# Attention stage: one rotation of two PSUM banks for all spare uses, at most three maximum steps a group, 65-column V sums, and two of three low-part subtractions on GpSimd

**Profiler page.** The page is one execution under the profiler, slowest core; times in us unless marked ns, Lnnn a source line. Parts: engine busy times, 40 slices in busy tenths (PEclk is TensorE's granted clock), DMA queues, the critical chain, the costliest instruction groups (busy, mean ns, idle before and its releaser), DMA issues.

```text
span 5921.8 us, 107952 instructions; the slowest of 8 cores (5907.4 to 5921.8 us)
## 1 busy us (share of the span) xinstructions
PE 5002.5 (84%) x38359; PEld 2733.8 (46%) x38946; DVE 3610.9 (61%) x5002; ACT 2797.7 (47%) x3271; POOL 1338.1 (23%) x890
## 2 busy tenths in 40 slices
PE   5999888777777777777777777777999999999999
PEld 2444444334444444444444444445444444444444
DVE  5444677567777777777777777776224555555554
ACT  3333211127777777777777777777101222222222
POOL 0000111114444443444333433434100000000000
PEclk9999999899999999999999999999999999999999
DMA  6787778750221211222101111101542111111111
GB/s 207 177 178 168 171 180 182 147 121 4 46 48 41 48 31 26 48 47 41 44 10 43 44 37 44 30 23 44 196 162 70 58 43 54 47 43 58 43 49 38
DMA packets 237478, 457.50 MB, mean 77 GB/s; under 512 B 84032, under 2 KB 145600, under 8 KB 236960
## 3 DMA queue, kind: packets, MB, share of 16 engines
q1 hardware_dynamic: 200288, 319.98, 21.1%
q0 software_dynamic: 36672, 130.57, 9.2%
HBM read 320.06 MB, written 130.29 MB: 76 GB/s over the span
## 4 chain that ended last, share of the span: by engine, by line
PE 64%; DVE 11%; issue 11%; DMA 6%; ACT 5%; SPq 2%; DVEq 0%; ACTq 0%; POOL 0%; POOLq 0%
PE MX L770 8%; PE bk L1267 7%; PE bk L1258 7%; PE bk L1253 7%; PE SB L809 6%; PE SB L808 6%; DVE mx L776 5%; DMA v_s<-vst 3%; PE CX L834 3%; PE CX L843 2%; PE pq L457 2%; PE pq L459 2%; PE pq L458 2%; PE bk L1132 2%; PE bk L1133 2%
## 5 line engine op out<-in xcount | busy, mean ns | idle before, releaser
L776 DVE TENSOR_REDUCE mx<-MX 128x1 f32<-128x512 f32 x2048 | 1357.4, 687 | 256.5 <-PE MX L770 225.0
L920 POOL TENSOR_TENSOR el<-ef,eh 128x1024 bf16<-128x1024 f32 x512 | 1093.2, 2135 | 1701.7 <-ACT ef L907 1464.5
L904 ACT ACTIVATE eh<-SB 128x1024 bf16<-128x1024 f32 x1024 | 1061.4, 1037 | 746.2 <-PE SB L809 671.7
L770 PE MATMUL MX<-KA,QB 128*128 128x512 bf16 x1893 | 737.6, 390 | 595.7 <-DVE mx L776 557.2
L907 ACT ACTIVATE ef<-SB 128x1024 f32<-128x1024 f32 x1024 | 1059.3, 1035 | 0.0
L913 DVE TENSOR_TENSOR el<-ef,eh 128x1024 bf16<-128x1024 f32 x512 | 647.0, 1264 | 559.6 <-PE MX L770 238.4
L808 PE MATMUL SB<-QA,KA 128*128 128x512 bf16 x1868 | 727.4, 389 | 50.0 <-DVE mx L776 25.6
L809 PE MATMUL SB<-QB,KB 128*128 128x512 bf16 x1924 | 747.1, 388 | 16.8 <-ACT ef L907 7.2
L770 PEld LDWEIGHTS MX<-KA,QB 128*128 128x128 bf16 x2048 | 201.9, 99 | 864.5 <-issue 770.6
L834 PE MATMUL CX<-vt,eh 128*128 128x129 bf16 x6144 | 588.5, 220 | 0.0
L1258 PE MATMUL bk<-wu,xqT 128*128 128x512 fp8e4 x2048 | 483.8, 379 | 2.2 <-DVE hh L1347 2.2
(11 more groups left out here) (150 smaller groups left out, 6128.8 us busy)
## 6 DMA issues: line engine op xcount, KB each, us to landing
wst<-wg POOLq DMA_DIRECT2D x64, 512.0 KB, 7.2
qk_s<-stg SPq DMA_DIRECT2D x256, 128.0 KB
wst<-wu POOLq DMA_DIRECT2D x64, 512.0 KB, 7.4
wst<-wd POOLq DMA_DIRECT2D x64, 512.0 KB, 6.6
v_s<-vst SPq DMA_DIRECT2D x64, 260.0 KB, 13.1
vt<-v_s SPq DMA_DIRECT2D x32, 520.0 KB, 14.3
xt<-x SPq DMA_DIRECT2D x32, 512.0 KB, 14.0
xn_s<-xt SPq DMA_DIRECT2D x32, 512.0 KB, 10.0
```

The costliest lines, as they stand in the source:

```text
L770: e.matmul(MX[k % 2][:], QB[b][h][:, 128 * i:128 * i + 128], KA[b][h][:, 512 * kc:512 * kc + 512], start=True, stop=True).then_inc(PE.h, P ...
L776: e.tensor_reduce(mx[:, 16 * h + i, kc:kc + 1], MX[k % 2][:], AX, OP.max).then_inc(DVE.h, DVE.up("mx", P, h, k))
L904: e.activation(eh[G % NEH][:], SB[G % 2][:], AF.Exp, scale=0.125).then_inc(ACT.h, ACT.up("eh", G))
L920: e.tensor_tensor(el[G % NEL][:], ef[G % NEF][:], eh[G % NEH][:], OP.subtract).then_inc(POOL.h, POOL.up("el", G))
```

**Timings so far.**

- time, median of 3 runs (lowest): 5938.62 us (5926.72 us)
- profiled execution: its time, its span: 5923.34 us, 5921.8 us
- TensorE busy, whole span: 5002.5 us, 84%
- VectorE, ScalarE, GpSimd busy: 3610.9, 2797.7, 1338.1 us
- maximum step on VectorE, L776: 2048 of 687 ns
- subtraction on VectorE, L913: 512 of 1264 ns
- subtraction on GpSimd, L920: 512 of 2135 ns
- from 1400 to 2400 us (attention): TensorE, VectorE, ScalarE, GpSimd busy: 759.23, 734.14, 723.78, 412.64 us of 1000
- granted TensorE clock in that stretch: 0.98 of full speed

**Reference program.**

```python
xn = _layernorm(x)                                   # x: [16, 2048, 1024]
# s = attention layer on xn: second layer norm, qkv, rope, 16 heads of 64
scores = einsum('bhqd,bhkd->bhqk', q, k) / sqrt(64)
attn = softmax(scores, axis=-1)
ctx = einsum('bhqk,bhkd->bhqd', attn, v)
s = ctx @ W_out + b_out + X
# g = silu of a BitLinear feed-forward on xn (ternary weights, 8-bit activations)
x = x + s * silu(ffn(xn))
```

**Change tried.** Every use of the two `MX` banks (maximum steps, the transposes of the maxima, the transposes of the context) gets a number in one sequence, `USE`; use j takes bank j % 2 and waits for VectorE to have read use j - 2. The 64 maximum steps are spread over 29 groups, two or three in each, in place of two and three by turns; the transposes follow in the last three. Both context copies out of the banks go to VectorE, where one was on ScalarE. The V sums of a query tile take 65 columns for each of the four tiles and the product with V's low part is added into the same columns, so that two matmuls, of 65 and of 64 columns, stand for one of 129, and the later addition on VectorE falls away. Groups with G % 3 == 2 have their subtraction on VectorE, all others on GpSimd.

```diff
-        cu = [sb(p2, "cu%d" % i, [128, 1032]) for i in range(2)]
+        cu = [sb(p2, "cu%d" % i, [128, 520]) for i in range(2)]
...
         def p2_gpsimd(e):
-            for i in range(2):
-                for c in range(2):
-                    e.memset(cu[i][:, 516 * c:516 * c + 64], 0.0).then_inc(POOL.h, POOL.up("gap"))
             for P in range(NPAIR):
                 if P < 8:
                     if P:
...
                 if P == 8:
                     e.wait_ge(DVE.h, DVE.at("wolo", 7))
                     e.dma_start(out=wos[:], in_=b_out.partition_broadcast(128)).then_inc(BOL.h, BOL.up("bo"))
-                for G in range(64 * P + 1, 64 * P + 64, 2):
-                    pool_el(e, G)
-                    if block_end(G - 4 + LAG) is not None:
-                        pool_clo(e, block_end(G - 4 + LAG))
+                for G in range(64 * P, 64 * P + 64):
+                    if not vector_el(G):
+                        pool_el(e, G)
+                    if G and block_end(G - 1) is not None:
+                        pool_clo(e, block_end(G - 1))
...
-        def max_steps(P, g):
-            i = g % 32 - 2
-            k = 5 * (i // 2) + 2 * (i % 2)
-            ks = range(k, min(64, k + 2 + i % 2)) if i >= 0 else ()
-            if g < 32:
-                return [(P, 1, k) for k in ks]
-            return [(P + 1, 0, k) for k in ks] if P + 1 < NPAIR else []
+        def mx_uses(P, g):
+            i = g % 32
+            P1, h = (P, 1) if g < 32 else (P + 1, 0)
+            if P1 < NPAIR and i < 29:
+                return [("max", P1, h, k) for k in range(64 * i // 29, 64 * (i + 1) // 29)]
+            if P1 < NPAIR and i == 29:
+                return [("nm", P1, h)]
+            if 0 < P and g in (30, 31):
+                return [("ct", P - 1, g - 30, 0), ("ct", P - 1, g - 30, 1)]
+            return []
+        USE = {}
+        for k in range(64):
+            USE[("max", 0, 0, k)] = k
+        USE[("nm", 0, 0)] = 64
+        for P in range(NPAIR):
+            for g in range(64):
+                for u in mx_uses(P, g):
+                    USE[u] = len(USE)
+        def pe_bank(e, *use):
+            j = USE[use]
+            if j >= 2:
+                e.wait_ge(DVE.h, DVE.at("bank", j - 2))
+            else:
+                e.wait_ge(DVE.h, DVE.at("xt", 7, 7))
+            return j % 2
+        def bank_done(*use):
+            DVE.points[("bank", USE[use])] = DVE.n
 
         def pe_max(e, P, h, k):
             b, i, kc = P % 2, k // 4, k % 4
             if k == 0 and h == 0:
                 e.wait_ge(KM[b].h, KM[b].at("km", P))
-            if k >= 2:
-                e.wait_ge(DVE.h, DVE.at("mx", P, h, k - 2))
-            elif P == 0 and h == 0:
-                e.wait_ge(DVE.h, DVE.at("xt", 7, 7))
-            else:
-                e.wait_ge(DVE.h, DVE.at("nmT", *((P, 0) if h else (P - 1, 1))))
-                if h == 0 and P >= 2:
-                    if k == 0:
-                        e.wait_ge(ACT.h, ACT.at("cto", P - 2, 1))
-                    else:
-                        e.wait_ge(DVE.h, DVE.at("cto", P - 2, 1))
-            e.matmul(MX[k % 2][:], QB[b][h][:, 128 * i:128 * i + 128], KA[b][h][:, 512 * kc:512 * kc + 512],
+            m = pe_bank(e, "max", P, h, k)
+            e.matmul(MX[m][:], QB[b][h][:, 128 * i:128 * i + 128], KA[b][h][:, 512 * kc:512 * kc + 512],
                      start=True, stop=True).then_inc(PE.h, PE.up("mx", P, h, k))
 
         def dve_max(e, P, h, k):
             i, kc = k // 4, k % 4
             e.wait_ge(PE.h, PE.at("mx", P, h, k))
-            e.tensor_reduce(mx[:, 16 * h + i, kc:kc + 1], MX[k % 2][:], AX, OP.max
+            e.tensor_reduce(mx[:, 16 * h + i, kc:kc + 1], MX[USE["max", P, h, k] % 2][:], AX, OP.max
                             ).then_inc(DVE.h, DVE.up("mx", P, h, k))
+            bank_done("max", P, h, k)
 
...
             for r in range(4):
                 w = eh[G % NEH][:, 512 * c + 128 * r:512 * c + 128 * r + 128]
-                if r == 0:
-                    e.matmul(CX[c][:, 0:65], w, v[:, 64:129], start=(t == 0), stop=False)
-                    e.matmul(CX[c][:, 0:64], w, v[:, 0:64], start=False, stop=False)
-                else:
-                    o = 129 * r - 64
-                    e.matmul(CX[c][:, o:o + 129], w, v[:, 0:129], start=False, stop=False)
+                e.matmul(CX[c][:, 65 * r:65 * r + 65], w, v[:, 64:129], start=(t == 0 and r == 0), stop=False)
+                e.matmul(CX[c][:, 65 * r:65 * r + 64], w, v[:, 0:64], start=False, stop=False)
 
...
                 w = el[G % NEL][:, 512 * c + 128 * r:512 * c + 128 * r + 128]
-                ins = e.matmul(CX[c][:, 129 * r:129 * r + 65], w, vt[b][h][:, t, 64:129], start=False,
+                ins = e.matmul(CX[c][:, 65 * r:65 * r + 65], w, vt[b][h][:, t, 64:129], start=False,
                                stop=(t == 15 and r == 3))
...
+        def vector_el(G):
+            return G % 3 == 2
         def wait_el(e, G):
 
-            if G % 2:
+            if vector_el(G):
+                e.wait_ge(DVE.h, DVE.at("el", G))
+            else:
                 e.wait_ge(POOL.h, POOL.at("el", G))
+        def pe_ct(e, P, qh, k):
+            if P + 1 < NPAIR:
+                bank = MXB[pe_bank(e, "ct", P, qh, k)]
             else:
-                e.wait_ge(DVE.h, DVE.at("el", G))
-        def pe_ct(e, P, qh, banks):
-            B = 4 * P + 2 + qh if P + 1 < NPAIR else 4 * P + 3
-            for k, src in enumerate((chn, cln)):
-                if k == 0:
-                    e.wait_ge(ACT.h, ACT.at("chi", B))
-                else:
-                    e.wait_ge(POOL.h, POOL.at("clo", B))
-                if qh == 0 and P + 1 < NPAIR:
-                    e.wait_ge(DVE.h, DVE.at("nmT", P + 1, 1))
-                elif qh and k == 0:
-                    e.wait_ge(ACT.h, ACT.at("cto", P, 0))
-                elif qh:
-                    e.wait_ge(DVE.h, DVE.at("cto", P, 0))
-                for r in range(8):
-                    ins = e.transpose(banks[k][:, 128 * r:128 * r + 128], src[P % 2][:, 8 * qh + r, :], identb[:])
-                ins.then_inc(PE.h, PE.up("ct", P, qh, k))
+                bank = pb[k]
+                if qh:
+                    e.wait_ge(DVE.h, DVE.at("cto", P, 0, k))
+            B = 4 * P + 3
+            if k == 0:
+                e.wait_ge(ACT.h, ACT.at("chi", B))
+            else:
+                e.wait_ge(POOL.h, POOL.at("clo", B))
+            for r in range(8):
+                ins = e.transpose(bank[:, 128 * r:128 * r + 128], (chn, cln)[k][P % 2][:, 8 * qh + r, :], identb[:])
+            ins.then_inc(PE.h, PE.up("ct", P, qh, k))
+        def dve_ct(e, P, qh, k):
+            e.wait_ge(PE.h, PE.at("ct", P, qh, k))
+            if P:
+                e.wait_ge(CS2.h, CS2.at("ctx", P - 1))
+            bank = MXB[USE["ct", P, qh, k] % 2] if P + 1 < NPAIR else pb[k]
+            e.tensor_copy((ch, cl)[k][:, 1024 * qh:1024 * qh + 1024], bank[:]).then_inc(DVE.h, DVE.up("cto", P, qh, k))
+            if P + 1 < NPAIR:
+                bank_done("ct", P, qh, k)
 
...
-                    steps = max_steps(P, g)
-                    slots = {0: [], 1: [1], 2: [0, 2], 3: [0, 1, 3]}[len(steps)]
+                    uses = mx_uses(P, g)
+                    slots = {0: [], 1: [3], 2: [0, 2], 3: [0, 1, 2]}[len(uses)]
                     for slot in range(4):
                         if slot < 2:
                             pe_scores(e, P, g, slot)
...
                             for c in range(2):
                                 (pe_pv_hi if slot == 2 else pe_pv_lo)(e, G - LAG, c)
                         if slot in slots:
-                            pe_max(e, *steps[slots.index(slot)])
-                    if g == 28:
-                        pe_nm(e, P, 1)
-                    if g in (30, 32) and P:
-                        pe_ct(e, P - 1, (g - 30) // 2, MXB)
-                    if g == 60 and P + 1 < NPAIR:
-                        pe_nm(e, P + 1, 0)
+                            kind, *at = uses[slots.index(slot)]
+                            if kind == "max":
+                                pe_max(e, *at)
+                            elif kind == "nm":
+                                pe_nm(e, *at)
+                            else:
+                                pe_ct(e, *at)
...
-                e.copy(cu[B % 2][:, 516 * c + 64:516 * c + 516], CX[c][:, 0:452]).then_inc(ACT.h, ACT.up("cx", B, c))
+                e.copy(cu[B % 2][:, 260 * c:260 * c + 260], CX[c][:, 0:260]).then_inc(ACT.h, ACT.up("cx", B, c))
 
         def dve_cn(e, B):
-            u = cu[B % 2][:].rearrange("p (r f) -> p r f", f=129)
+            u = cu[B % 2][:].rearrange("p (r f) -> p r f", f=65)
             e.wait_ge(ACT.h, ACT.at("cx", B, 1))
-            e.wait_ge(POOL.h, POOL.at("gap"))
-            e.wait_ge(DVE.h, DVE.n)
-            e.reciprocal(rz[:], u[:, :, 128]).then_inc(DVE.h, DVE.up())
```

(51 more changed lines are left out.)

**Effect.** Faster: a run takes 3.9% less time than it did.

The changed kernel takes 0.961 of the time of the kernel before (95% interval 0.9575 to 0.9644), 3.9% less where 6.5% was forecast. Its time is 5703 to 5706 us after 5923 to 5944 us before; the median of all its executions, 6032.87 us, is not the change's, since in some of them the cores of one die ran at a lower granted clock, and the ratio and the traces read here leave those cores out.

What follows compares the result with a forecast made beforehand. A loop through VectorE, TensorE and ScalarE was taken to bound attention: 2.42 us a group against 2.82, so 992 groups at 0.40 us save 395 us, 5930 to about 5540. Forecast 5545 us, 5450 to 5680 in 8 of 10 cases.

Steps and rivals of the forecast that it cites:

- The loop: Attention: VectorE's subtraction, maximum step, bank, scores and ScalarE's exponential set the pace; 7.25 us per three groups, 2.42 a group.
- 0.8 was reckoned: Attention, one turn of three groups: ScalarE stands idle for some 0.8 us before the scores.
- 6.0 to 6.3 were: Attention, one turn: ScalarE's own work on three groups, at 2.0 to 2.1 us each.
- plus about 0.3 for groups with three steps and the block ends: Attention, one turn of three groups: allowance of about 0.3 us for three-maximum-step groups and block ends.
- the 395 forecast: Attention: 992 groups with maximum steps, each 0.40 us shorter, give 395 us of gain.
- the danger that VectorE's subtraction would be slowed: Attention: subtraction at 2.06 us beside GpSimd adds 0.8 a turn; with weight loads, about 5930 us; within 2% given 0.05.
- 0.05 more was forecast: Attention, TensorE: six more matmuls a group, against columns saved, add 0.05 to about 2.1 us.
- The feared price of 0.1 us for each weight load: Attention, TensorE: six extra matmuls a group at 0.1 us each would lengthen a turn by 1.2 us.
- the context copies that move to VectorE: Attention: ScalarE's context copies moving to VectorE were called rare and given no time of their own.

Runs made afterwards that it cites:

- the rest alone: Changed kernel with VectorE's subtraction in every second group again in place of every third: attention 2708.2 us, ratio to the kernel before 0.9708.

**Why the forecast had the direction right and the size wrong.**

**What the change gained, and why.** The attention stage became 231 us shorter (2863.0 to 2632.1 us), 2.826 to 2.594 us a group. The main cause is that VectorE subtracts in every third group in place of every second: with that alone, in the kernel before, the stage was 144 us shorter. Each such subtraction waits for ScalarE, holds up the maximum steps behind it in VectorE's fixed order, and so a PSUM bank for which TensorE stands; TensorE stood 0.53 us a group for a bank before and 0.37 with the split alone. The one rotation of the banks and the 65-column sums are worth 79 us more (69 to 93 over the cores; the split 142 to 169). The waits for ScalarE's context copies, some 40 us in the kernel before, are gone with them; how much each of the two gave was not run. The new spread of the steps is worth nothing clear (with the old spread put back the stage was 8 us longer on one core and 13 us shorter on another). These are steps in one order; taken out of the finished change, the split is worth 76 us, since the two kinds of gain shorten the same wait.

**The loop was right.** The forecast followed one turn, from a subtraction on VectorE over a maximum step, the bank and the scores to the next exponential, and put three groups without the extras at 6.95 us (7.25 less the 0.3 for them). Plain groups of the changed kernel, with two maximum steps and no block end, take 2.34 us, three of them 7.0. In a plain turn of 7.07 us ScalarE stood idle for 1.08 us where 0.8 was reckoned, and its own three groups took the other 6.0 where 6.0 to 6.3 were; the two differences offset each other.

**The step that failed: "plus about 0.3 for groups with three steps and the block ends", in a turn of three groups.** The forecast named no row for this term. (A block end comes every 16 groups, when the sums of a query tile are copied out and normalised.) It measured 0.71: the six groups around the two block ends of a head took 19.8 us where six plain ones take 14.0, which is 5.8 / 32 x 3 = 0.54 a turn, and groups with three steps elsewhere, with their followers, took some 0.45 us more each, 0.17 a turn. With the plain groups that makes 2.58 us a group; 2.594 was measured, and 2.42 forecast. The 0.17 us between them, times the 992 groups, are 170 us of the 395 forecast. With the normalisation of the context left out for 52 of 64 blocks, the stage fell by another 114 us (89 to 114 on four cores) and the group to 2.46 us; scaled to all 64 blocks that is 110 to 140 us of the missing 164 (395 - 231).

**Why the profile before hid it.** The forecast read the mean of 2.82 us a group as the loop, since half of a turn of 5.69 us is 2.845. But it was a mean of two things: block ends that cost 6.2 us over the plain pace in 32 groups, and seven groups with few or no maximum steps that took 14.3 us in place of 19.9 and paid it back. The change spreads the steps over 29 groups and leaves nothing to pay with: the same seven groups take 16.8 us now and 16.4 at the plain pace. A mean that equals the loop's pace is no proof that nothing else is in it.

**GpSimd's work came back in a place not looked at.** The forecast named the danger that VectorE's subtraction would be slowed beside a GpSimd that works twice as often. GpSimd made 683 subtractions where it had made 512, a third more, and VectorE's subtraction went only from 1.26 to 1.29 us in the mean: 42 of 341 were slowed, by 0.5 us each, where 107 of 512 had been, by 0.2. (The sum for that danger does not come out either: 7.25, 0.8 and 1.2 us are 9.25 us, 3.08 a group, which would be about 6190 us and not the 5930 named.) But the normalising product went from 0.69 to 1.39 us in the mean, 1.85 in the median of the 42 blocks of 64 where it fell beside a subtraction on GpSimd. With GpSimd made to wait until the product was done, it took 0.69 us in all 64 blocks and the stage was 47 us shorter (37 to 47 on four cores). So of the 110 to 140 us of the block ends, some 40 are this collision. It takes the split and the rest of the change together: with the split alone 3 of 64 products were slowed, and with the subtraction in halves in the changed kernel none. Moving the normalisation a group later in VectorE's order gave 32 us, and the collision came less often there, in 23 of 64 blocks.

**TensorE's clock had a part that the forecast left out.** Behind block ends, after TensorE had stood up to 2.5 us for a bank, the granted clock fell to 1.2 GHz, and a matmul of 512 columns took 0.63 us in place of 0.38. The attention stage had 143 us at that level before, 225 with the split alone, 89 after the change, 34 with GpSimd held off the product and 10 with most of the normalisation left out; so part of what the later steps gained may run over the clock. In the changed kernel the four groups from the second block end of a head on took 13.2 us where the clock fell (18 of 26 heads) and 12.0 where it did not. As an estimate, at most half of the time at the lower level is lost, some 44 us of the changed kernel's stage. No run holds the clock apart from the waits ahead of it. The rest of the block ends' cost is the work and the wait for ScalarE's copies in VectorE's queue, and the runs do not part these further.

**The terms that held or hardly counted.** TensorE's 64- and 65-column matmuls follow each other at 0.03 us after the change as before, so that a group's sums with the high part take 0.49 us where they took 0.46; 0.05 more was forecast. The feared price of 0.1 us for each weight load did not appear. The forecast put the context copies that move to VectorE at nothing because they are rare; the waits for them on ScalarE had come to some 40 us, and whether their end is a gain of that size is not shown.

**What to carry to other kernels.**

Take the pace of a loop from undisturbed turns, and then list apart what the mean holds beyond it, by place in the longer cycle: rare work in an engine's fixed order can cost as much as a whole part of the change, and cheap turns can hide it until the change fills them. When work moves from one engine to another that it was seen to collide with, check every long instruction of the first one for overlap, not only the one that moved. Gains that shorten the same wait don't add up: 144 us for the split alone and 155 us for the rest alone were 231 together.

**What the runs showed of the hardware.**

A VectorE product of two SBUF operands that starts while a GpSimd subtraction is under way ends only after it. In the changed kernel 22 of the 64 products started with no GpSimd subtraction under way and took 0.69 us; the other 42 started beside one, and each ended 0.55 us after that one's end, whether it had 0.38 or 1.3 us to go. In one of them GpSimd's instruction had 1.29 us to go when the product started; 1.29 + 0.69 is 1.98, within 0.13 of the 1.85 measured. So it is a stop until GpSimd is done and not a sharing of bandwidth. VectorE's subtraction does the same: the 42 slowed ones each ended 1.08 us after a GpSimd instruction. With GpSimd held off the product all 64 took 0.69 us. The maximum steps, which read PSUM, stayed at 687 ns while GpSimd's busy time rose from 413 to 580 us in 1000.

The Trainium skill says this in "SBUF — State Buffer", section "SBUF: two separate sides": VectorE and GpSimd share a pair of ports under an exclusive lock, and a VectorE instruction with two SBUF inputs blocks fully against a GpSimd instruction that reads SBUF and started first. The trace agrees, with 1.85 us against 0.69. The section "Who interferes with whom" has `tensor_reduce` on trn2 as never in conflict; the 687 ns agree.
